# GpSimd's subtractions and prefill in pieces, in a fused attention and mixture-of-experts kernel

## The edit

The two low-part subtractions (one instruction of 2 x 512 columns each) become four of 256 columns, each of the two linear residues (512 columns) becomes two of 256, and the prefill (4 x 128 columns) becomes four of 128. The semaphore counts follow: `low` now rises by 8 per group, `lin_res` by 4, `x0` by 4. The order on each engine stays.

```diff
--- before.py
+++ after.py
@@ -1315,7 +1315,7 @@
 
             def stack(n, pair):
                 s, par = n % 3, n % 2
-                sp.wait_ge(S.low, 2 * n + pair + 1 + START)
+                sp.wait_ge(S.low, 8 * n + 4 * pair + 4 + START)
                 sp.wait_ge(S.stack[pair][par], 144 * (n // 2) + START)
                 for i in range(2):
                     sp.dma_start(part_d[par][2 * pair + i].rearrange("c p t -> p c t"), parts[:, i]).then_inc(S.sent[pair], 16)
@@ -1465,7 +1465,8 @@
                 pool.wait_ge(S.hT_turn, n - 1 + START)
                 pool.wait_ge(S.xsum, n - 1 + START)
                 pool.wait_ge(S.lnp, 12 * n + 12 + START)
-                V.tensor_tensor(X1[n % 2], XN[n % 4], bcb[:, :].unsqueeze(1).to_broadcast([P, GT, D]), ALU.add).then_inc(S.x0, 1)
+                for j in range(GT):
+                    V.tensor_tensor(X1[n % 2][:, j, :], XN[n % 4][:, j, :], bcb[:, :], ALU.add).then_inc(S.x0, 1)
 
             def residual(n):
                 pool.wait_ge(S.x1, GT * (n + 1) + START)
@@ -1489,9 +1490,15 @@
                 pool.wait_ge(S.sent[1], 32 * n + START)
                 V.tensor_copy(parts[:, :, 1, :], res).then_inc(S.mid, 1)
 
+            def lowest():
+                for i in range(2):
+                    for h in range(2):
+                        c = slice(h * 2 * P, (h + 1) * 2 * P)
+                        V.tensor_tensor(parts[:, i, 2, c], res[:, i, c], parts[:, i, 1, c], ALU.subtract).then_inc(S.low, 1)
+
             def split_softmax_low(n):
                 pool.wait_ge(S.mid, 2 * n + 1 + START)
-                V.tensor_tensor(parts[:, :, 2, :], res, parts[:, :, 1, :], ALU.subtract).then_inc(S.low, 1)
+                lowest()
 
             def linear_min(n):
                 pool.wait_ge(S.afree, aturn["p", n, 5] + 1 + START)
@@ -1511,17 +1518,19 @@
 
             def linear_residue(n, i):
                 pool.wait_ge(S.high, 4 * n + 3 + i + START)
-                pool.wait_ge(S.low, 2 * n + 1 + START)
-                V.tensor_tensor(res[:, i, :], (QF[n % 3], Y32[:, 1, :])[i], parts[:, i, 0, :], ALU.subtract).then_inc(S.lin_res, 1)
+                pool.wait_ge(S.low, 8 * n + 4 + START)
+                for h in range(2):
+                    c = slice(h * 2 * P, (h + 1) * 2 * P)
+                    V.tensor_tensor(res[:, i, c], (QF[n % 3], Y32[:, 1, :])[i][:, c], parts[:, i, 0, c], ALU.subtract).then_inc(S.lin_res, 1)
 
             def split_linear_mid(n):
-                pool.wait_ge(S.lin_res, 2 * n + 2 + START)
+                pool.wait_ge(S.lin_res, 4 * n + 4 + START)
                 pool.wait_ge(S.sent[0], 32 * (n + 1) + START)
                 V.tensor_copy(parts[:, :, 1, :], res).then_inc(S.mid, 1)
 
             def split_linear_low(n):
                 pool.wait_ge(S.mid, 2 * n + 2 + START)
-                V.tensor_tensor(parts[:, :, 2, :], res, parts[:, :, 1, :], ALU.subtract).then_inc(S.low, 1)
+                lowest()
 
             def key_max(n):
                 pool.wait_ge(S.kmin, n + 1 + START)
@@ -1698,13 +1707,13 @@
             def softmax_part(n, i):
                 src = bank("p", n, 2 + i)
                 act.wait_ge(S.sent[1], 32 * n + START)
-                act.wait_ge(S.low, 2 * n + START)
+                act.wait_ge(S.low, 8 * n + START)
                 V.activation(parts[:, i, 0, :], src, ACT.Identity, bias=bfm[:, i:i + 1]).then_inc(S.high, 1)
                 V.activation(res[:, i, :], src, ACT.Identity, bias=bfm[:, i:i + 1]).then_inc(S.afree, 1)
 
             def linear_part(n, i):
                 src = bank("p", n, 4 + i)
-                act.wait_ge(S.low, 2 * n + START)
+                act.wait_ge(S.low, 8 * n + START)
                 V.activation(Y32[:, i, :], src, ACT.Identity, scale=(RSQ, 1.0)[i], bias=bfm[:, 2 + i:3 + i]).then_inc(S.afree, 1)
 
             def router_exp(n):
@@ -1978,7 +1987,7 @@
             def add_mixed(v):
                 n, j = divmod(v, GT)
                 dve.wait_ge(S.mix, v + 1 + START)
-                dve.wait_ge(S.x0, n + 1 + START)
+                dve.wait_ge(S.x0, v + 1 + START)
                 V.tensor_tensor(X1[n % 2][:, j, :], psT[:, 2, :], X1[n % 2][:, j, :], ALU.add).then_inc(S.x1, 1)
 
             def hidden_stats(v):
```

## The program it belongs to

```python
xn = _ln(x, g1, b1)
attn_out = _swa(xn, Wqkv_a, bqkv_a, Wp_a, bp_a)       # softmax attention, window of 128, 16 heads of 8
ssm_out = _linattn(xn, Wqkv_s, bqkv_s, Wo_s, bo_s)    # q, k = elu(.) + 1.0001, causal, chunks of 128
mixed = (attn_out + ssm_out) @ Wo + bo
x1 = x + mixed
h = _ln(x1, gm, bm)
```

## Baseline

| | |
|---|---|
| time, median of 3 runs | 2574.22 us (2560.68 to 2586.54) |
| profiled execution, its own time | 2558.06 us |
| its span | 2556.3 us |
| TensorE busy | 2038.7 us (80%) |
| VectorE busy | 1334.5 us (52%) |
| GpSimd busy | 1503.2 us (59%) |
| ScalarE busy | 854.3 us (33%) |
| chain that ended last | PE 63%, POOL 14%, issue 11%, DVE 6%, DMA 3%, ACT 1% |
| mean granted clock of TensorE | 0.831 of full speed |

### One profiled run, no edit

The page is one execution under the profiler, slowest core; times in us unless marked ns, Lnnn a source line. Parts: engine busy times, 40 slices in busy tenths (PEclk is TensorE's granted clock), DMA queues, the critical chain, the costliest instruction groups (busy, mean ns, idle before and its releaser), DMA issues.

```text
span 2556.3 us, 63068 instructions
## 1 busy us (share of the span) xinstructions
PE 2038.7 (80%) x20734; PEld 1339.0 (52%) x20734; DVE 1334.5 (52%) x4071; ACT 854.3 (33%) x1629; POOL 1503.2 (59%) x2118
## 2 busy tenths in 40 slices
PE   2479898998898898889889887889869977999300
PEld 1235555545455455445455556776645537999300
DVE  2436557656755675575565663333349981222122
ACT  1123334333433343334333343444315532333100
POOL 5544447545645564465464455556777776666676
PEclk9657679868968898797786999999979988999655
DMA  1644335343533533352342343334211112222222
GB/s 32 111 62 72 64 59 95 70 72 67 90 58 60 94 74 66 64 92 57 72 77 50 60 141 92 92 91 143 80 49 43 45 48 65 70 69 70 61 77 77
DMA packets 174346, 187.44 MB, mean 73 GB/s; under 512 B 26537, under 2 KB 152242, under 8 KB 171058
## 3 DMA queue, kind: packets, MB, share of 16 engines
q1 hardware_dynamic: 120242, 132.06, 26.2%
q0 software_dynamic: 16896, 34.64, 5.7%
q10 hardware_dynamic: 36992, 17.83, 2.3%
HBM read 110.52 MB, written 73.40 MB: 72 GB/s over the span
## 4 chain that ended last, share of the span: by engine, by line
PE 63%; POOL 14%; issue 11%; DVE 6%; DMA 3%; ACT 1%; SPq 0%; POOLq 0%; DVEq 0%; ACTq 0%
POOL big L874 8%; PE ring L794 8%; PE psA L2188 5%; PE psA L802 4%; PE psL L802 3%; PE ring L2127 3%; PE ring L2155 3%; PE psL L2199 3%; PE psL L2202 3%; POOL xs_d L629 3%; PE ring L2117 3%; PE ring L2267 3%; PE ring L2271 2%; PE ring L2147 2%; PE ring L2171 2%
## 5 line engine op out<-in xcount | busy, mean ns | idle before, releaser
L1652 ACT ACTIVATE arena<-ring 128x512 f32<-128x512 f32 (+1 forms) x512 | 290.9, 570 | 718.2 <-PE psA L2188 555.7
L1891 DVE TENSOR_REDUCE arena<-ring 128x3 f32<-128x480 f32 (+1 forms) x368 | 223.3, 607 | 354.8 <-PE ring L2155 275.6
L1552 POOL TENSOR_SCALAR_AFFINE_SELECT arena<-arena 128x256 f32<-128x256 f32 x224 | 110.0, 491 | 368.6 <-ACT arena L1652 367.4
L874 POOL DMA_INDIRECT big<-ys_d,arena x256 | 247.7, 967 | 94.8 <-issue 94.4
L794 PE MATMUL ring<-arena 128*128 128x128 f32 x1632 | 239.1, 283 | 28.3 <-DVE arena L849 13.4
L794 PEld LDWEIGHTS ring<-arena 128*128 128x128 f32 x1632 | 205.7, 193 | 55.6 <-issue 46.7
L754 POOL COPY arena<-big 128x258 f32 (+1 forms) x272 | 138.1, 508 | 154.9 <-PE ring L794 51.7
L1908 DVE TENSOR_TENSOR arena<-arena,keep 128x512 f32<-128x512 f32 x224 | 202.1, 902 | 12.1 <-ACT arena L1652 12.0
L1897 DVE TENSOR_TENSOR arena<-ring,tri 128x512 f32<-128x512 f32 x256 | 174.2, 680 | 46.7 <-PE ring L2171 46.6
L2188 PE MATMUL psA<-arena,VA 128*9 128x128 f32 x3840 | 182.1, 304 | 14.9 <-issue 14.0
L891 DVE SCALAR_TENSOR_TENSOR X<-big,wk,X 128x128 f32<-128x128 f32 x256 | 73.0, 347 | 208.6 <-DMA big<-ys_d,arena 207.4
(11 more groups left out here) (353 smaller groups left out, 4736.9 us busy)
## 6 DMA issues: line engine op xcount, KB each, us to landing
part_d<-arena SPq DMA_DIRECT2D x64, 384.0 KB, 3.1
big<-part_d SPq DMA_DIRECT2D x154, 128.0 KB
arena<-xs_d SPq DMA_DIRECT2D x272, 64.0 KB, 1.8
ys_d<-big ACTq DMA_DIRECT2D x136, 128.0 KB, 1.9
X<-part_d SPq DMA_DIRECT2D x70, 128.0 KB
big<-part_d SPq DMA_DIRECT2D x22, 384.0 KB
arena<-in_L_attn_x_dram SPq DMA_DIRECT2D x32, 256.0 KB, 11.4
big<-part_d SPq DMA_DIRECT2D x22, 256.0 KB
```

Source lines behind the costliest of these rows:

```text
L874: nc.gpsimd.indirect_dma_start(out=dst[:, k, j, :], out_offset=None, in_=ys_d[layer][:, :], in_offset=bass.IndirectOffsetOnAxis(ap=rows[:, ...
L1652: V.activation(PB[q % 4].rearrange("p a b c -> p (a b c)")[:, 0:n], src[:, 0:n], ACT.Exp, scale=RSQ)\
L1891: V.tensor_reduce(mmax[:, j, hs[0]:hs[-1] + 1], src.rearrange("p (h u) -> p h u", u=w), AX_X, ALU.max)\
```

## Timing with the edit

New time over old: 0.966, so faster.

The kernel with pieces takes 2461.26 us (median of 4 runs, 2459.83 to 2506.97), the kernel before 2567.45 us (4 runs, 2536.07 to 2586.54). The ratio is taken over the fast runs, those within 1.5% of the kernel's fastest, 2460.8 us after (three runs) and 2548.4 before (two) in the mean; it is 0.966, 95% interval 0.955 to 0.977: 3.4% faster. The profiled execution has a span of 2459.4 us, 97 us less than before's 2556.3, and a mean granted clock of 0.864 in place of 0.831.

What follows compares the result with a forecast made beforehand. The prediction took TensorE to set the pace where the change acts, with GpSimd's long subtractions holding VectorE up. Its terms, -13 - 4 - 2 + 5 = -14 us, gave 2560 us, range 2535 to 2588.

Steps and rivals of the forecast that it cites:

- the wait alone: VectorE's minimum held by GpSimd's softmax low part under attention: up to 1.4 us saved each, about 13 us in all.
- The linear low part: GpSimd's low-part subtraction in the linear part: 4 us allowed as gain from cutting it into pieces.
- the residues: GpSimd's linear residues, cut into pieces: 2 us allowed as gain.
- That the prefill brings nothing: GpSimd's prefill in pieces: no gain allowed, since its consumer runs much later.
- GpSimd's extra time: Start costs of 160 more GpSimd instructions: some 35 us, most of it in idle time ahead of its selections.
- The 5 us of it that were put on the path: The part of GpSimd's added start costs counted as lengthening the kernel: 5 us.
- The way to the other side: GpSimd's 35 us delay selections TensorE waits for, and minima meet another piece: about 2595 us; chance of slower 0.10.

## Review

### Why the prediction was wrong

**The main cause of the measured 3.4%** is that GpSimd's whole softmax subtraction no longer holds VectorE's minimum for its full length. With that one instruction alone in pieces the kernel took 2487.0 us, with all other pieces but not this one 2548.3 us, and the kernel before 2579.4 us on the same chip. With the subtraction replaced by one GpSimd instruction of 1.94 us that doesn't hold VectorE (and doesn't make the true low part), no piece anywhere, it took 2479.1 us; with the hold kept and GpSimd's work only made longer, 2591.3 us. TensorE's clock goes with the hold: of 13 tiles behind it, 7, 11 and 11 lost clock in the traces of the three kernels that hold, and 2, 3 and 2 in those of the three that don't or hold for less.

**Where the gain lies, and the step that failed.** The prediction had the mechanism, a held minimum that TensorE waits for, and sized it as the wait alone: 1.4 us in two thirds of at most 14 groups, 13 us. The term measured 60.6 us, by the third tiles of 13 groups (312.1 us before, 251.5 after). The sum lacked TensorE's clock. The hold left TensorE without work for 1.96 us in the group that was looked at (1.63 in every other group); right behind that its granted clock fell to 0.5, and in 7 of 13 groups the tile that follows ran at 0.55 to 0.79 of full speed, 23.5 to 31.0 us in place of 19.3 or 20.5. With the pause at 1.13 or 0.80 us, 2 of 13 tiles lose clock, one of them only to 0.92. That is 50 of the 60.6 us. The row of the clock, in tenths of full speed for 40 equal slices of the span, stood on the profile's page of before; all through attention, from its third slice to its 24th, it swings between 5 and 9:

```profile
PEclk9657679868968898797786999999979988999655
```

**The term's other numbers.** A minimum met the softmax subtraction in 14 of 14 groups, not in two thirds. The wait on the path is shorter by 0.83 us a group, not by 1.4: the first piece still runs when the minimum is queued, and holds it for 0.53 us.

**The small terms.** The linear low part (4 us allowed) and the residues (2 us) can't be told from nothing: 2548.3 us without the softmax part, with runs from 2509 to 2593, against 2521 to 2601 before. The linear low part held a minimum too, in 11 groups before and for 0.6 to 1.7 us, so a hold by itself doesn't say what its end is worth. That the prefill brings nothing wasn't tried alone; it held one minimum before, for 0.53 us.

**The costs.** GpSimd's extra time was put at 35 us, for 160 more instructions, and measured 40; the pieces make 176 more, at 0.23 us each. That most of it falls into idle time holds: GpSimd still waits 305.2 + 61.5 us ahead of its selections (460.5 us before). The 5 us of it that were put on the path can't be read apart. The way to the other side, 2595 us by late selections, did not come about.

**What stays open.** 44 us of the 97 us between the two traces lie in the first and second tiles of the groups, ahead of the hold; the fourth tiles are 8 us longer after. The 44 us don't go with the hold: the first and second tiles took 654 us before and 609 after, but 654 in the fast kernel whose subtraction was replaced, and 614 in the one that kept the hold and had the rest in pieces. They may go with that rest: with the softmax subtraction alone in pieces these tiles took 638 us. But with no piece at all, only GpSimd's work made longer, they took 626, and with one trace of each kernel this can't be told from chance. The long pauses of TensorE there differ from trace to trace.

The Trainium skill, in "SBUF — State Buffer", section "Who interferes with whom", says that a VectorE instruction with two inputs in SBUF contends with a GpSimd instruction that reads SBUF. For the subtraction the trace agrees: the minimum, two inputs from SBUF, ended 0.55 us after it in all 14 groups. For the maximum with an added constant it doesn't: 1.94 us, read from SBUF, and 14 of 14 minima inside it took 0.68 us. The measurement decides: which instructions hold has to be read form by form.

### What to carry to other kernels

A wait that TensorE sees is not priced by its length alone: look at the granted clock behind it, in windows of a few us, in several repetitions of the loop, and price the work that follows at both levels. Where VectorE and GpSimd share a stage, look for an instruction of one that ends a fixed time (here 0.55 us) after one of the other; a long instruction with two inputs on the engine that has time to spare may be better cut up, even if that engine pays for it (40 us here). And to separate holding from mere duration, put in an instruction as long that doesn't hold.

### What the runs showed of the hardware that wasn't expected

Not each long GpSimd instruction holds VectorE's minimum. The subtraction does, the max and add with constants doesn't, and the per-partition subtract and multiply of the hidden rows (0.8 us) doesn't either: of 7 minima that started inside it before, 6 took 0.68 us and one 0.77. The minimum and maximum with constants on 1024 columns (1.04 us) does hold: the three minima that started inside it before took 1.22 to 1.54 us and ended 0.54 or 0.55 us after it.

A pause of TensorE of 1.63 or 1.96 us was followed by half the clock, but not each time: of the 13 groups before, 6 kept it. That may be why the runs of the kernel before lie 2% apart (2536 to 2587 us); it wasn't tried.

TensorE's longest pauses in attention that the profile puts under "issue", 3.5 to 11.2 us, lie 7 to 19 us into a group in both kernels, many at the same lines, and end 1.4 to 2.0 us after a 16 KB packet of the instruction queue has landed; in the one of 11.22 us, which began at 1045.64 us in the kernel before, that packet started 7.8 us into the pause and took 1.6 us. Of the waits of TensorE in attention (us in total, times, longest), before:

```profile
PE ring L2271 <- DVE arena L1891: 26.1, 20, 2.0
PE ring L2155 <- issue: 25.8, 4, 8.2
PE psL L2202 <- issue: 24.7, 3, 11.2
```

After:

```profile
PE ring L2280 <- DVE arena L1900: 16.5, 28, 1.1
PE ring L2164 <- issue: 10.0, 3, 5.7
...
PE psL L2211 <- issue: 7.3, 2, 5.3
```

The first line of each is the pause behind the held minimum, 2.0 and 1.1 us at most. What makes the instruction packets late, with the stacked transfers running at that time, wasn't tried.
